# Moving the copy of the maxima row from ScalarE to VectorE, right behind the negation, in an attention and mixture-of-experts kernel

## The chip, the cores and the metric

The kernel runs on one core of a Trainium2 chip. The metric is the device time of one execution in microseconds (us). TensorE (PE, with its weight loads written PEld), VectorE (DVE), ScalarE (ACT), GpSimd (POOL) and SyncE (SP, which only issues DMAs here) each run their own instruction stream in order and meet through semaphores.

## What is computed

The reference is one adaLN transformer block on an input of 8 batches x 1024 positions x 256 columns in float32. Cut to what matters here:

```
h = layernorm(x) * (1 + ca) + sa
proj = einsum('bpv,havn->bhapn', h, w_qkv)          # 16 heads, 64 columns each
scores = einsum('bhqn,bhkn->bhqk', q, k) / 8         # 1024 x 1024 per batch and head
attn = softmax(scores, axis=-1)                      # uses the maximum of each row of scores
x = x + ga * (einsum('bhqk,bhkn->bqhn', attn, v).reshape(b, p, h * n) @ w_o)
h = layernorm(x) * (1 + cb) + sb
x = x + gb * experts(h)                              # 8 experts, the 512 best tokens each
```

## The kernel before

**Stages.** `attention_phase` comes first and takes nearly all of the time; `ffn_phase` (routing and the experts) follows and is not touched. The attention runs over G = 128 groups g, one for each pair of batch and head. Around a group's own scores it prepares the next two groups: while the exponentials of group g are made, the maxima of the scores of group g + 1 are found, and the projections of g + 1 (second half) and g + 2 (first half) are made.

**One group.** `project(g, h)` (L932) writes q and k of half h of the 1024 positions into one PSUM bank, `ms_ps`: q on partitions 0 to 63, k on partitions 64 to 127. Each is split into a high and a low part, so that products of rounded operands give float32 accuracy. ScalarE makes the high parts (`high_q`, L508, and `high_k`, L512), VectorE the low ones by subtraction (`lows`, L664 and L666), which also frees `ms_ps` for the next use. `max_tile` (L954) computes approximate scores, 128 queries at a time, into `max_ps` (two PSUM banks), and VectorE reduces each half of them (`reduce_max`, L681). After the eighth tile `negate` (L685) makes the negated row maxima of all 1024 queries, 128 partitions x 8. `max_row` (L961) turns these into one row of 1024 numbers in partition 0 of `max_ps` with 8 small matmuls against the identity. That row is copied into partition 64 of the operand tile `q_lc` (`crow`, L516), next to the low part of q in partitions 0 to 63.

**Scores.** A tile of 128 keys x 1024 queries is made in two passes into `st_ps`: `scores_first` (L969) multiplies the high parts, and `scores_last` (L977) multiplies `k_h1` with `q_lc`. Partition 64 of `k_h1` holds ones, so the second pass also adds the row of negated maxima to the scores. ScalarE then takes the exponential (L537) and a float16 high part of it (L543), GpSimd the low part (L459), and `weighted` (L998, L1003) multiplies these by v.

**What sets the order.** Every engine's stream is written out by hand. At the end of group g, TensorE runs `max_tile(g + 1, 7)`, `project(g + 2, 0)`, `max_row(g + 1)`, then of the next group the first passes of tiles 0 and 1 and the second passes of tiles 0 and 1. The second pass of tile 0 waits for `crow_ok` (L975), which the copy of the row raises. It is the only wait on `crow_ok`. ScalarE's stream at that place is `phi_tile(8g + 7)` (L543), `high_q(g + 2, 0)`, `crow(g + 1)`, `high_k(g + 2, 0)`, and then the exponential of tile 0 of the next group. VectorE's is `negate(g + 1)`, then `lows(g + 2, 0)`, which waits for `high_k(g + 2, 0)`. SyncE's `double_q` and `double_k` copy high parts to other partitions and wait for the high copies, not for the row.

Of the kernel before, what the change touches and what calls it, by code (L numbers as in the profile page):

```python
# [12 lines left out]
ACT = mybir.ActivationFunctionType  # L13
# [47 lines left out]
def attention_phase(nc, k):  # L61
    B, P, D, H, N, E = k["B"], k["P"], k["D"], k["H"], k["N"], k["E"]
# [4 lines left out]
    G = B * H  # L67
# [107 lines left out]
    with ExitStack() as ctx:  # L175
# [325 lines left out]
        @block.scalar  # L501
        def _(act):
            act.wait_ge(const_ld, 16 * N_CONST)
            nc.scalar.activation(sig_t[:], c_t[:], ACT.Exp, scale=-1.0).then_inc(c_exp, 1)

            def high_q(g, h):
                act.wait_ge(ms_full, filled("P", g, h))
                nc.scalar.activation(q_hh[g % 2][0:N, half_cols(h)], ms_ps[0:N, :], ACT.Copy).then_inc(high_ok, 1)  # L508

            def high_k(g, h):  # L510
                act.wait_ge(ms_full, filled("P", g, h))
                nc.scalar.activation(k_hl[g % 2][0:N, half_cols(h)], ms_ps[N:2 * N, :], ACT.Copy).then_inc(high_ok, 1)  # L512

            def crow(g):
                act.wait_ge(crow_mm, g + 1)
                nc.scalar.activation(q_lc[g % 2][N:N + 1, :], max_ps[0:1, :], ACT.Copy).then_inc(crow_ok, 1)  # L516

            def value_high(gi, f):
                act.wait_ge(ms_full, filled("V", gi, f))
                if gi >= 2:  # L520
                    act.wait_ge(pv_mm, 4 * HG * (gi - 1))
                nc.scalar.activation(v_all[gi % 2][:, 2 * f:2 * f + 2, :, 0:N],  # L522
                                     ms_ps[:].rearrange("p (k h n) -> p k h n", k=2, n=N), ACT.Copy).then_inc(vhi_ok, 1)

            def heads_turned(pg, half):
                act.wait_ge(ms_full, filled("T", pg, half))
                nc.scalar.activation(heads_t[:, pg % NP, half_cols(half)], ms_ps[:], ACT.Copy).then_inc(ms_free, 2)  # L527

            def h2_turned(b, a, kt):
                act.wait_ge(ms_full, filled("H", b, a, kt))  # L530
                nc.scalar.activation(h2_t[:, kt, :], ms_ps[:], ACT.Copy).then_inc(ms_free, 2)

            def exp_tile(n):
                act.wait_ge(st_mm, n + 1)
                if n >= RB:
                    act.wait_ge(plo_ok, n - RB + 1)
                nc.scalar.activation(prob[:, n % RB, :], st_ps[n % 2][:], ACT.Exp, scale=SCALE).then_inc(exp_ok, 1)  # L537

            def phi_tile(n):
                if n >= RP:  # L540
                    act.wait_ge(pv_mm, 4 * ((n - RP) // NQ + 1))
                act.wait_ge(exp_ok, n + 1)
                nc.scalar.activation(p_hi[:, n % RP, :], prob[:, n % RB, :], ACT.Copy).then_inc(phi_ok, 1)  # L543

            for h in range(2):
                high_q(0, h)
                high_k(0, h)
            for f in range(4):
                value_high(0, f)
            high_q(1, 0)  # L550
            crow(0)
            high_k(1, 0)
            act.wait_ge(mods_st, 32)
            for g in range(G):
                n = g * NQ
                exp_tile(n)
                phi_tile(n)
                exp_tile(n + 1)
                if g + 1 < G:
                    high_q(g + 1, 1)  # L560
                    high_k(g + 1, 1)
                phi_tile(n + 1)
                for j in (2, 3):
                    exp_tile(n + j)
                    phi_tile(n + j)
                if turned_early(g) is not None:
                    heads_turned(turned_early(g), 1)
                if routed(g):
                    h2_turned(*routed(g), 0)
                if values_first(g):  # L570
                    value_high(*values_first(g))
                exp_tile(n + 4)
                phi_tile(n + 4)
                if values_second(g):
                    value_high(*values_second(g))
                if routed(g):
                    h2_turned(*routed(g), 1)
                for j in (5, 6):
                    exp_tile(n + j)
                    phi_tile(n + j)  # L580
                if turned_late(g) is not None:
                    heads_turned(turned_late(g), 0)
                exp_tile(n + 7)
                phi_tile(n + 7)
                if g + 2 < G:
                    high_q(g + 2, 0)
                if g + 1 < G:
                    crow(g + 1)
                if g + 2 < G:
                    high_k(g + 2, 0)  # L590
            heads_turned(G // 2 - 1, 0)
            heads_turned(G // 2 - 1, 1)
            for a in range(2):
                h2_turned(B - 1, a, 0)
                h2_turned(B - 1, a, 1)

        @block.vector
        def _(dve):
# [72 lines left out]
            def value_low(gi, f):  # L671
                n_values[0] += 1
                dve.wait_ge(vhi_ok, n_values[0])
                nc.vector.tensor_tensor(v_all[gi % 2][:, 2 * f:2 * f + 2, :, N + 1:2 * N + 1],
                                        ms_ps[:].rearrange("p (k h n) -> p k h n", k=2, n=N),
                                        v_all[gi % 2][:, 2 * f:2 * f + 2, :, 0:N], ALU.subtract).then_inc(ms_free, 2)
# [6 lines left out]
            def negate(g):  # L683
                dve.wait_ge(max_red, (g + 1) * (2 * NQ))
                nc.vector.tensor_reduce(neg_max[:], row_max[:], AX.X, ALU.max, negate=True).then_inc(neg_ok, 1)  # L685

            def collect(g, p):
                m = 4 * g + p
# [97 lines left out]
            for f in range(4):  # L786
                reduce_max(0, 2 * f)
                reduce_max(0, 2 * f + 1)
                if f == 3:
                    negate(0)  # L790
                value_low(0, f)
            lows(1, 0)

            for g in range(G):
                b, t = divmod(g, H)
                more = g + 1 < G
                if g > 0:
                    collect(g - 1, 0)
                if b + 1 < B:
                    if t in (2, 3):  # L800
                        stats_of_x(b + 1, t - 2)
                    if t == 4:
                        moments_of_x()
                    if t in (5, 6):
                        norm_of_x(b + 1, t - 5)
                if b > 0:
                    if t in (6, 10):
                        moments_of_x1((t - 6) // 4)
                    if t in (7, 11):
                        h2_rows(b - 1, (t - 7) // 4)  # L810
                if more:
                    lows(g + 1, 1)
                if g > 0:
                    collect(g - 1, 1)
                if more:
                    reduce_max(g + 1, 0)
                if next_norm(g):
                    modulate(next_norm(g), 0)
                if g > 0:
                    collect(g - 1, 2)  # L820
                if more:
                    reduce_max(g + 1, 1)
                if values_first(g):
                    value_low(*values_first(g))
                if next_norm(g):
                    modulate(next_norm(g), 1)
                if g > 0:
                    collect(g - 1, 3)
                if more:
                    reduce_max(g + 1, 2)  # L830
                if values_second(g):
                    value_low(*values_second(g))
                if next_norm(g):
                    modulate(next_norm(g), 2)
                if more:
                    reduce_max(g + 1, 3)
                if projected_out(g):
                    add_out(*projected_out(g))
                if more:
                    reduce_max(g + 1, 4)  # L840
                    reduce_max(g + 1, 5)
                if next_norm(g):
                    modulate(next_norm(g), 3)
                if routed(g):
                    add_bias(*routed(g))
                if more:
                    reduce_max(g + 1, 6)
                    reduce_max(g + 1, 7)
                    negate(g + 1)
                if g + 2 < G:  # L850
                    lows(g + 2, 0)
            for p in range(4):
# [776 lines left out]
```

## Time and profile before

| what | value |
|---|---|
| median of 3 runs | 4261.96 us (4253.81 to 4263.45) |
| the profiled execution | 4262.43 us |
| its span in the trace | 4260.5 us |
| groups of the attention | 128 |
| busy share PE / DVE / ACT / POOL | 89% / 61% / 66% / 61% |
| granted TensorE clock, mean | 0.957 |

The span runs from the first to the last instruction; the execution's own time is 1.9 us longer. Busy shares are means over the whole span. A wait of one engine matters for the end only if the others do not wait for something else anyway, so the stretch around the changed instruction is read row by row.

### The profile page before, as it was taken

What the parts mean: (1) busy time and instruction counts of PE and PEld (TensorE: products, weight loads), DVE (VectorE), ACT (ScalarE), POOL (GpSimd) and SP (SyncE); (2) the same over time, 40 slices, a digit from 0 to 9 for tenths busy, and PEclk for the clock granted to TensorE, in tenths of its full rate; (3) what the DMA queues carried; (4) which work ended last, traced back from release to release, by engine and by line L of the source; (5) the groups of instructions that cost most, each with busy time, mean ns of one, the idle gap of its engine ahead of it and who ended that gap; (6) DMA issues with size and microseconds to landing.
All of it is one profiled execution on the core that took longest, in us unless ns stands there. A gap on an engine that the chain in (4) does not pass through costs nothing. (4 is left out here: it accounts for less than half of the span.)

```text
span 4260.5 us, 74359 instructions
## 1 busy us (share of the span) xinstructions
PE 3795.4 (89%) x29213; PEld 2780.9 (65%) x29214; DVE 2617.1 (61%) x4979; ACT 2817.3 (66%) x3155; POOL 2601.6 (61%) x1689
## 2 busy tenths in 40 slices
PE   6999998999989998999999998999899999982587
PEld 3666766676666766677666766677676666661465
DVE  5665667655656566655666566656756556635564
ACT  2777776677767776677766776777767776650244
POOL 2777666666656666666666665666666666651264
PEclk8999999999999999999999999999999999995799
DMA  2111111111111111111111111111111111102143
GB/s 51 43 28 33 31 43 32 38 37 39 28 30 46 38 27 33 35 36 43 27 43 33 36 31 29 45 28 41 31 39 37 32 25 36 34 25 59 49 114 83
DMA packets 192365, 167.15 MB, mean 39 GB/s; under 512 B 106768, under 2 KB 162072, under 8 KB 192032
## 3 DMA queue, kind: packets, MB, share of 16 engines
q1 hardware_dynamic: 184352, 149.86, 14.0%
q0 software_dynamic: 7680, 12.72, 1.5%
q8 instruction: 225, 3.69, 0.4%
q14 instruction: 108, 0.88, 0.1%
HBM read 74.13 MB, written 21.29 MB: 22 GB/s over the span
## 5 line engine op out<-in xcount | busy, mean ns | idle before, releaser
L459 POOL TENSOR_TENSOR p_lo<-prob,p_hi 128x1024 f16<-128x1024 f32 x1024 | 2196.9, 2146 | 1269.3 <-ACT p_hi L543 1267.5
L681 DVE TENSOR_REDUCE row_max<-max_ps 128x1 f32<-128x512 f32 x2048 | 1311.7, 683 | 143.6 <-PE max_ps L954 138.8
L537 ACT ACTIVATE prob<-st_ps 128x1024 f32<-128x1024 f32 x1024 | 1045.3, 1021 | 499.1 <-PE st_ps L977 496.0
L543 ACT ACTIVATE p_hi<-prob 128x1024 f16<-128x1024 f32 x1024 | 1080.7, 1055 | 83.5 <-ACT prob L537 1.9
L954 PE MATMUL max_ps<-k_hl,q_hh 128*128 128x512 f32 x2048 | 818.6, 454 | 171.1 <-DVE k_hl L666 99.9
L969 PE MATMUL st_ps<-q_hh,k_hl 128*128 128x512 f32 x2048 | 724.4, 445 | 0.0
L998 PE MATMUL pv_ps<-v_all,p_hi 128*128 128x129 f16 x8192 | 651.9, 224 | 5.2 <-ACT p_hi L543 3.4
L977 PE MATMUL st_ps<-q_lc,k_h 128*128 128x512 f32 x2048 | 631.7, 400 | 18.7 <-ACT q_lc L516 6.5
L954 PEld LDWEIGHTS max_ps<-k_hl,q_hh 128*128 128x128 f32 x2048 | 370.0, 193 | 405.1 <-DVE row_max L681 239.6
L998 PEld LDWEIGHTS pv_ps<-v_all,p_hi 128*128 128x128 f16 x8192 | 492.5, 99 | 124.9 <-issue 109.4
L664 DVE TENSOR_TENSOR q_lc<-ms_ps,q_hh 64x512 fp32r<-64x512 f32 x256 | 174.4, 681 | 559.8 <-ACT k_hl L512 559.8
L932 PE MATMUL ms_ps<-h_t,wqk 128*128 128x512 f32 x1024 | 497.7, 609 | 6.0 <-DVE k_hl L666 3.5
L977 PEld LDWEIGHTS st_ps<-q_lc,k_h 128*128 128x128 f32 x2048 | 376.7, 189 | 149.9 <-issue 70.6
L969 PEld LDWEIGHTS st_ps<-q_hh,k_hl 128*128 128x128 f32 x2048 | 365.9, 190 | 120.2 <-issue 60.5
L694 DVE TENSOR_REDUCE pv_sum<-pv_ps 128x128 f32<-128x256 f32 x512 | 217.5, 425 | 339.3 <-PE pv_ps L1003 335.0
L1003 PE MATMUL pv_ps<-v_all,p_lo 128*128 128x65 f16 x8192 | 422.1, 194 | 1.6 <-POOL p_lo L459 1.6
L1003 PEld LDWEIGHTS pv_ps<-v_all,p_lo 128*128 128x128 f16 x8192 | 351.5, 99 | 1.8 <-POOL p_lo L459 1.8
L940 PE MATMUL ms_ps<-wv_sb,h_t 128*128 128x256 f32 x1024 | 254.1, 392 | 44.0 <-ACT heads_t L527 32.3
L932 PEld LDWEIGHTS ms_ps<-h_t,wqk 128*128 128x128 f32 x1024 | 185.9, 192 | 143.1 <-issue 125.0
L522 ACT ACTIVATE v_all<-ms_ps 128x512 f16<-128x512 f32 x128 | 76.6, 598 | 285.4 <-PE ms_ps L940 285.4
L940 PEld LDWEIGHTS ms_ps<-wv_sb,h_t 128*128 128x128 f32 x1024 | 194.5, 194 | 95.5 <-ACT heads_t L527 49.6
L923 PE MATMUL ms_ps<-wo_sb,heads_t 128*128 128x256 f32 x1024 | 244.0, 381 | 12.9 <-DVEq L705 6.1
(182 smaller groups left out, 3293.1 us busy)
## 6 DMA issues: line engine op xcount, KB each, us to landing
q_hh<-q_hh SPq DMA_DIRECT2D x256, 128.0 KB, 2.2
k_h<-k_hl SPq DMA_DIRECT2D x128, 256.0 KB, 2.9
wqk<-in_L_attn_w_qkv_dram SPq DMA_DIRECT2D x256, 64.0 KB, 2.1
w_sb<-in_L_ffn_w_dram SPq DMA_DIRECT2D x16, 1024.0 KB, 6.5
xin<-in_L_attn_inputs_dram SPq DMA_DIRECT2D x8, 1024.0 KB, 6.2
wo_sb<-in_L_attn_w_o_dram SPq DMA_DIRECT2D x16, 512.0 KB, 4.5
x_sb<-in_L_attn_inputs_dram SPq DMA_DIRECT2D x16, 512.0 KB, 4.0
out_dram<-x_sb SPq DMA_DIRECT2D x16, 512.0 KB, 3.6
```

The lines of the kernel that those rows point to most:

```text
L459: nc.gpsimd.tensor_tensor(p_lo[:, n % RP, :], prob[:, n % RB, :], p_hi[:, n % RP, :], ALU.subtract).then_inc(plo_ok, 1)
L537: nc.scalar.activation(prob[:, n % RB, :], st_ps[n % 2][:], ACT.Exp, scale=SCALE).then_inc(exp_ok, 1)
L543: nc.scalar.activation(p_hi[:, n % RP, :], prob[:, n % RB, :], ACT.Copy).then_inc(phi_ok, 1)
L681: nc.vector.tensor_reduce(row_max[:, i, h:h + 1], max_ps[:, half_cols(h)], AX.X, ALU.max).then_inc(max_red, 1)
L923: mm = nc.tensor.matmul(ms_ps[:, 0:D], heads_t[:, a * (NP // 2) + i, tile_cols(q)], wo_sb[:, a, i, :], start=(i == 0), stop=(i == NP // 2 ...
L932: mm = nc.tensor.matmul(ms_ps[:], wqk[g % 2][:, kt].rearrange("p a n -> p (a n)"), h_t[:, kt, half_cols(h)], start=(kt == 0), stop=(kt == ...
L940: mm = nc.tensor.matmul(ms_ps[:, i * HG * N:(i + 1) * HG * N], h_t[:, kt, tile_cols(2 * f + i)], wv_sb[:, kt, (gi % 4) * HG:(gi % 4 + 1) * ...
L954: mm = nc.tensor.matmul(max_ps[:, half_cols(h)], q_hh[u][:, tile_cols(i)], k_hl[u][:, half_cols(h)], start=True, stop=True)
L969: nc.tensor.matmul(st_ps[j % 2][:, half_cols(h)], k_hl[g % 2][:, tile_cols(j)], q_hh[g % 2][:, half_cols(h)], start=True, stop=False)
L977: mm = nc.tensor.matmul(st_ps[j % 2][:, half_cols(h)], k_h1[g % 2][:, tile_cols(j)], q_lc[g % 2][:, half_cols(h)], start=False, stop=True)
L998: nc.tensor.matmul(o, p_hi[:, (n + kb) % RP, tile_cols(q)], v_all[gi % 2][:, kb, g % HG, 0:VHI], start=(kb == 0), stop=False)
L1003: mm = nc.tensor.matmul(o[:, 0:VLO], p_lo[:, (n + kb) % RP, tile_cols(q)], v_all[gi % 2][:, kb, g % HG, 0:VLO], start=False, stop=(kb == N ...
```

## The change

The function `crow` moves from ScalarE's stream into VectorE's, and it becomes a plain tensor copy with the same operands: the same row of 1 x 1024 float32 in PSUM is read, the same row of `q_lc` is written, and `crow_mm` is waited for and `crow_ok` raised as before. On VectorE it stands right behind `negate(g + 1)` and ahead of `lows(g + 2, 0)`. On ScalarE `high_k(g + 2, 0)` now follows `high_q(g + 2, 0)` directly. TensorE's, GpSimd's and SyncE's streams are unchanged.

```diff
-            def crow(g):
-                act.wait_ge(crow_mm, g + 1)
-                nc.scalar.activation(q_lc[g % 2][N:N + 1, :], max_ps[0:1, :], ACT.Copy).then_inc(crow_ok, 1)
-
...
             high_q(1, 0)
-            crow(0)
             high_k(1, 0)
...
                 if g + 2 < G:
                     high_q(g + 2, 0)
-                if g + 1 < G:
-                    crow(g + 1)
                 if g + 2 < G:
                     high_k(g + 2, 0)
...
+            def crow(g):
+                dve.wait_ge(crow_mm, g + 1)
+                nc.vector.tensor_copy(q_lc[g % 2][N:N + 1, :], max_ps[0:1, :]).then_inc(crow_ok, 1)
...
                 value_low(0, f)
+            crow(0)
             lows(1, 0)
...
                     negate(g + 1)
+                    crow(g + 1)
                 if g + 2 < G:
                     lows(g + 2, 0)
```

## Rows read from the trace of the kernel before

**Rows 1.** The page's first part: span, and busy us, share, instructions by engine.

```profile
span 4260.5 us, 74359 instructions
PE 3795.4 (89%) x29213; PEld 2780.9 (65%) x29214; DVE 2617.1 (61%) x4979; ACT 2817.3 (66%) x3155; POOL 2601.6 (61%) x1689
```

**Rows 2.** Timeline of PE, one group boundary: start, length, engine, line, operation.

```profile
1213.62 0.61 PE L961 MATMUL max_ps<-ident_bf,neg_max 128*1 128x128 bf16 x8
1214.16 1.21 PE L969 MATMUL st_ps<-q_hh,k_hl 128*128 128x512 f32 x4
1215.50 1.16 PE L977 MATMUL st_ps<-q_lc,k_h 128*128 128x512 f32 x4
```

**Rows 3.** Timeline of ACT, the same boundary.

```profile
1213.72 0.59 ACT L508 ACTIVATE q_hh<-ms_ps 64x512 fp32r<-64x512 f32 x1
1214.34 1.02 ACT L516 ACTIVATE q_lc<-max_ps 1x1024 fp32r<-1x1024 f32 x1
1215.38 0.59 ACT L512 ACTIVATE k_hl<-ms_ps 64x512 fp32r<-64x512 f32 x1
1216.24 1.02 ACT L537 ACTIVATE prob<-st_ps 128x1024 f32<-128x1024 f32 x1 [0.26 <-PE st_ps L977]
```

**Rows 4.** Timeline of DVE and POOL, the same boundary.

```profile
1213.10 0.17 DVE L685 TENSOR_REDUCE neg_max<-row_max 128x8 bf16<-128x16 f32 x1
1216.01 0.68 DVE L664 TENSOR_TENSOR q_lc<-ms_ps,q_hh 64x512 fp32r<-64x512 f32 x1 [2.74 <-ACT k_hl L512]
1216.72 0.69 DVE L666 TENSOR_TENSOR k_hl<-ms_ps,k_hl 64x512 fp32r<-64x512 f32 x1
1218.10 0.42 DVE L694 TENSOR_REDUCE pv_sum<-pv_ps 128x128 f32<-128x256 f32 x1 [0.69 <-PE pv_ps L1003]
...
1213.80 2.14 POOL L459 TENSOR_TENSOR p_lo<-prob,p_hi 128x1024 f16<-128x1024 f32 x1 [1.49 <-ACT p_hi L543]
1218.49 2.14 POOL L459 TENSOR_TENSOR p_lo<-prob,p_hi 128x1024 f16<-128x1024 f32 x1 [2.55 <-ACT p_hi L543]
```

**Rows 5.** Timeline of PE, a tile of scores earlier in the group.

```profile
1206.81 0.62 PE L969 MATMUL st_ps<-q_hh,k_hl 128*128 128x512 f32 x2
1207.26 0.61 PE L977 MATMUL st_ps<-q_lc,k_h 128*128 128x512 f32 x2
```

**Rows 6.** Waits, whole run: who waited for whom, us, times, longest.

```profile
PEld st_ps L977 <- issue: 70.6, 128, 0.7
PE st_ps L977 <- ACT q_lc L516: 6.5, 42, 0.3
PE ms_ps L932 <- DVE k_hl L666: 3.5, 2, 2.7
```

**Rows 7.** Source view of the copy: duration ns min/median/max, first and last start.

```profile
L516 ACT ACTIVATE q_lc<-max_ps x128: 1012/1014/1016, 83.6 to 3777.5; 1x1024 fp32r<-1x1024 f32 x128
```

**Rows 8.** Timeline at another boundary, PE and ACT.

```profile
2122.61 0.61 PE L961 MATMUL max_ps<-ident_bf,neg_max 128*1 128x128 bf16 x8
2123.15 1.20 PE L969 MATMUL st_ps<-q_hh,k_hl 128*128 128x512 f32 x4
2124.49 0.71 PE L977 MATMUL st_ps<-q_lc,k_h 128*128 128x512 f32 x2
...
2123.34 1.01 ACT L516 ACTIVATE q_lc<-max_ps 1x1024 fp32r<-1x1024 f32 x1
```

**Rows 9.** Source views: VectorE's copies of float32 out of PSUM.

```profile
L1456 DVE COPY id_f<-c_ps x8: 211/212/213, 3977.3 to 4184.4; 16x64 f32<-16x64 f32 x8
L743 DVE COPY p_hi<-st_ps x1: 405/405/405, 27.5 to 27.5; 8x256 f32<-8x256 f32 x1
L1415 DVE COPY tot<-a_ps x2: 679/685/691, 3954.6 to 3955.2; 128x512 f32<-128x512 f32 x2
```

**Rows 10.** Source view: a VectorE reduction of 1024 columns of PSUM.

```profile
L761 DVE TENSOR_REDUCE top_w<-max_ps x1: 1202/1202/1202, 31.8 to 31.8; 128x1 f32<-128x1024 f32 x1
```

**Rows 11.** Timeline: a PE result and the VectorE instruction that waited for it.

```profile
1204.62 1.89 PE L923 MATMUL ms_ps<-wo_sb,heads_t 128*128 128x256 f32 x8
1206.54 0.42 DVE L703 TENSOR_TENSOR x_sb<-ms_ps,x_sb 128x256 f32<-128x256 f32 x1 [1.01 <-PE ms_ps L923]
```

**Rows 12.** Source views: VectorE instructions with one tensor operand, from PSUM, from SBUF.

```profile
L658 DVE TENSOR_SCALAR h_t<-ms_ps,mod_t x32: 798/801/811, 33.6 to 3307.0; 128x512 f32<-128x512 f32 x32
L652 DVE TENSOR_SCALAR xin<-xin,mean,rstd x64: 397/402/2266, 24.9 to 3047.6; 128x256 f32<-128x256 f32 x64
```

**Rows 13.** Table by stretch: us, busy us of each engine, granted clock, DMA share.

```profile
1214.00:1216.00 2.00, 1.87 (x11) 1.20 (x8) 0.00 (x0) 1.93 (x3) 1.94 (x1) 1.00 0.27 60
```

## The prediction

> **What bounds the kernel now.** I start at the page: PE is busy 89% of the span, every other engine 66% or less [rows 1], so the first question of any edit is whether it moves a PE instruction. The edit touches one instruction that occurs 128 times, once per group [rows 7], and the whole answer lies in the 5 us around it. I read the timelines of PE, ACT, DVE and POOL over one boundary between groups.
>
> PE ends the eight small matmuls that make the row at 1213.62 + 0.61 = 1214.23, and the first passes of two score tiles at 1214.16 + 1.21 = 1215.37; the second pass starts at 1215.50 [rows 2]. ACT ends the high part of q at 1213.72 + 0.59 = 1214.31, starts the copy of the row at 1214.34 and ends it at 1215.36 [rows 3]. So the second pass starts 0.14 behind the end of the copy. Is it the copy that holds it, or PE's own pace? In an undisturbed tile the second pass starts before the modelled end of the first: 1207.26 against 1206.81 + 0.62 = 1207.43, that is 0.17 earlier [rows 5]. At the boundary it starts 0.13 later. The difference, 0.30 us, is time in which PE stands still for the copy. The waits list names only 42 such cases, 6.5 us in all, but its row for the weight loads of the same line, "issue", has 128 cases, 70.6 us in all (0.55 each) and none over 0.7 [rows 6]: the wait on the copy is an instruction of PE's sequencer, so the list doesn't give it to ACT. 128 is the number of groups. Another boundary, 900 us later, has the same figures: the copy ends at 2123.34 + 1.01 = 2124.35, the second pass starts at 2124.49, 0.14 later [rows 8].
>
> At this point everybody waits for PE: ACT's next exponential waited 0.26 us for the second pass [rows 3], DVE's next sum waited 0.69 us for PE, POOL waited 2.55 us for ACT [rows 4]. What comes later in the group starts from these. **The end of the copy is a point through which every group passes**, and each 0.1 us there is worth 128 x 0.1 = 12.8 us, in either direction, though a gain stops at the 0.30 us that PE stands still.
>
> **The change part by part.**
>
> *ACT loses the copy.* 128 x 1.014 us = 130 us of ACT time go [rows 7]. It brings `high_k` forward from 1215.38 to about 1214.34, but the next thing on ACT is the exponential that waits for PE's second pass, with 0.26 us of idle time already [rows 3]. ACT will idle some 1.3 us there instead. Gain on the path: none. The copies of q and k by DMA are not moved: the one that could be issued at this place waits for `high_q`, which stays where it is.
>
> *DVE gains the copy.* After the negation, at 1213.10 + 0.17 = 1213.27, DVE was idle 2.74 us until `high_k` was there [rows 4]. The wait for `crow_mm` now blocks it from 1213.27 until the row is made at 1214.23; queued behind it are only the two subtractions of `lows`, which could not start before 1214.34 + 0.59 = 1214.93 in any case. Cost of the wait itself: none.
>
> *When does the copy start?* On ACT it started 1214.34 - 1214.23 = 0.11 behind the row, because `high_q` was in front of it [rows 2, 3]. A free DVE starts sooner: an instruction that waited for PE's result of 1204.62 + 1.89 = 1206.51 started at 1206.54, 0.03 later [rows 11]; with rounding I take 0.04. That is a gain of 0.07 us.
>
> *How long does it take?* No row shows VectorE copying 1024 columns. The nearest are its copies of float32 out of PSUM: 64 columns in 0.212 us, 256 in 0.405, 512 in 0.685 [rows 9]; the number of partitions (16, 8, 128) doesn't show in them, so one partition should not be cheaper. From 64 to 256 the slope is 1.005 ns a column, which gives 0.405 + 768 x 0.001005 = 1.18 us at 1024. From 256 to 512 it is 1.094, which gives 0.685 + 512 x 0.001094 = 1.25. A reduction that reads exactly 1024 columns of this same PSUM tile took 1.202 [rows 10]. I take 1.21, close to the last, which has the right length and source; the bounds are 1.18 and 1.25. On ACT the same copy took 1.014 [rows 7]. That is a loss of 0.20 us.
>
> *Sum for one group.* The copy ends at 1214.23 + 0.04 + 1.21 = 1215.48 instead of 1215.36: 0.12 us later. PE's second pass, 0.14 behind it, starts at 1215.62 instead of 1215.50. Over 128 groups 128 x 0.12 = **15.4 us slower**. With the bounds for the copy it is 128 x 0.09 = 11.5 to 128 x 0.16 = 20.5.
>
> The Trainium skill, "VectorE: DVE Perf Modes", section "The TRN2 errata — SBUF-src ops pay a fixed extra latency per instruction", speaks against this change too: it prices PSUM to SBUF at 120 + columns cycles at 0.96 GHz on VectorE and at 172 + columns at 1.2 GHz on ScalarE. As an estimate from that page this is 1.19 against 1.00 us for 1024 columns, and 0.19 - 0.07 = 0.12 us a group, the same sum; the trace agrees, with 1.014 us on ACT [rows 7] and 1.202 for the nearest work on DVE [rows 10].
>
> *DVE behind the copy.* `high_k` is ready at 1214.93, so `lows` starts at 1215.51 behind the copy, 0.50 before its old 1216.01, and ends at about 1216.91 instead of 1217.41. What waits for it on PE is the next projection: `L932 <- DVE k_hl` is 3.5 us in 2 cases over the whole run [rows 6], so at most 3.5 us can come back. DVE's next sum waited for PE with 0.69 us to spare and will have 1.3 [rows 4]: cover enough, and it would be gone only if the copy took over 1.8 us longer than forecast.
>
> *PE's clock.* It was 1.00 over the boundary [rows 13], the higher of its two levels (2.4 GHz). PE's pause there grows from 0.30 to 0.42 us. I cost that at nothing; no row shows a fall of the clock behind a pause of this size.
>
> The profiled execution took 4262.43 us against a median of 4261.96, so they can be compared directly. 4262.4 + 15.4 = 4277.8, and from the median 4277.4; a little may come back through `lows`. **Forecast: 4277 us.**
>
> **The rivals.**
>
> *1. VectorE copies faster than I think, and the kernel gets faster.* If a copy from PSUM moved two columns a cycle, as L652 seems to from SBUF (256 columns in 0.402 us with two per-partition operands, where L658 takes 0.801 for 512 from PSUM) [rows 12], it would take about 0.14 (what 64 columns in 0.212 us leave as a fixed part, at some 1.04 ns a column [rows 9]) + 512 x 0.00104 = 0.67 us. It would end at 1214.94, and PE would run on at its own pace: a gain of the whole 0.30 us a group, 128 x 0.30 = 38 us, or 4224. The point from which the sign turns is a copy of 1215.36 - 1214.27 = 1.09 us. Against it: 512 columns from PSUM took 0.685, which is one column at a time and no row from PSUM shows less [rows 9]. Chance 5%, and 2% for a small gain by something I don't see.
>
> *2. The delay is swallowed.* Later in the group PE or DVE may wait for something that doesn't start from this point, a DMA or POOL; then 4262 to 4270. For it speaks that PE is idle 11% of the span. Against it, ACT, DVE and POOL all wait here, directly or through ACT, for PE [rows 3, 4], so nothing of this group runs ahead of it. Chance 14%, for anything from no effect to just over half of the sum.
>
> *3. The copy waits for GpSimd.* POOL runs its subtraction from 1213.80 to 1215.94, right across the place where the copy would be [rows 4], and L652, whose source lies in SBUF, has a median of 0.402 but a maximum of 2.266 us [rows 12]. If the copy were held until POOL is done it would end at 1215.94 + 1.21 = 1217.15, 1.79 later, 128 x 1.79 = 229 us: 4491. Against it: L658, which also has one tensor operand but reads it from PSUM, stays within 798 to 811 ns in 32 cases [rows 12]. The Trainium skill, "SBUF — State Buffer", section "SBUF: two separate sides", states such an exclusive hold of a shared port pair for VectorE in a two-port mode; by the row on L658 a PSUM source stays out of it. Chance 3%.
>
> *4. The edit doesn't do what it says.* If DVE reached the copy later than the row, the start would be set by DVE's own work. The negation feeds the row, so it is always done first, and nothing stands between the two. Excluded.
>
> **How the numbers follow.** Forecast with its own range 4270 to 4284: 76%. Swallowed: 14%. Faster: 7%. Held by POOL: 3%. The range is 4264 to 4284: it takes in the bounds of the copy's length (4273 to 4283) and half of the swallowed case, and leaves out the fast copy and the POOL case. About 0.2% of the time, 8.5 us, is what a measurement of this kernel can tell from no change. Slower by more: 76 + 3 and 1 of case 2 = 80%. Within: 13%. Faster by more: 7%.
>
> **What would show each step.** In the changed profile the copy is a DVE row of 1.18 to 1.25 us, 128 times, starting about 0.04 behind the end of L961; PE's second pass starts about 0.14 behind its end and about 1.39 behind the end of L961 (now 1.27); `high_k` follows `high_q` directly; DVE's `lows` starts about 0.5 earlier; ACT is idle over 1 us before its exponential; the weight loads' "issue" wait of L977 grows from 0.55 to about 0.67 a group. A copy under 1.09 us, or a later stage of the group that becomes shorter by what this one gains, would make the prediction wrong.

## The result and the profile after

The changed kernel takes 4281.74 us (median of 5 runs, 4278.87 to 4286.52) against 4262.15 for the kernel before (5 runs, 4253.81 to 4270.88): a ratio of 1.0046, 95% interval 1.0029 to 1.0062. It is slower. The forecast was 4277. The profiled execution took 4282.49 us, 20.1 more than that of before. A later repeat of the same kernel (below) gave 4279.95 and 1.0038 (1.0023 to 1.0053).

The page of the changed kernel begins:

```profile
span 4280.6 us, 74359 instructions
PE 3800.4 (89%) x29213; PEld 2785.2 (65%) x29214; DVE 2772.7 (65%) x5107; ACT 2687.8 (63%) x3027; POOL 2601.4 (61%) x1689
```

Against [rows 1], ACT lost 128 instructions and 129.5 us, DVE gained 128 and 155.6. PE has the same instructions, and its busy time differs by 5 us of 3800. The boundary between two groups, the same one as in [rows 2 to 4], in the timelines of PE, ACT, DVE and POOL (start, length, engine, line, operation, idle time before it and what ended it):

```profile
1220.69 0.61 PE L960 MATMUL max_ps<-ident_bf,neg_max 128*1 128x128 bf16 x8
1221.23 1.19 PE L968 MATMUL st_ps<-q_hh,k_hl 128*128 128x512 f32 x4
1222.70 1.17 PE L976 MATMUL st_ps<-q_lc,k_h 128*128 128x512 f32 x4 [0.28 <-DVE q_lc L682]
...
1220.80 0.59 ACT L508 ACTIVATE q_hh<-ms_ps 64x512 fp32r<-64x512 f32 x1
1221.41 0.59 ACT L512 ACTIVATE k_hl<-ms_ps 64x512 fp32r<-64x512 f32 x1
1223.43 1.02 ACT L533 ACTIVATE prob<-st_ps 128x1024 f32<-128x1024 f32 x1 [1.42 <-PE st_ps L976]
...
1221.34 1.22 DVE L682 CAST q_lc<-max_ps 1x1024 fp32r<-1x1024 f32 x1 [1.00 <-PE max_ps L960]
1222.58 0.68 DVE L657 TENSOR_TENSOR q_lc<-ms_ps,q_hh 64x512 fp32r<-64x512 f32 x1
1225.31 0.42 DVE L691 TENSOR_REDUCE pv_sum<-pv_ps 128x128 f32<-128x256 f32 x1 [1.31 <-PE pv_ps L1002]
...
1220.86 2.14 POOL L459 TENSOR_TENSOR p_lo<-prob,p_hi 128x1024 f16<-128x1024 f32 x1 [1.45 <-ACT p_hi L539]
```

The row's matmuls end at 1221.30, the copy starts at 1221.34 and ends at 1222.56, and PE's second pass starts at 1222.70. That is 1.40 us behind the end of the row, where it was 1215.50 - 1214.23 = 1.27 [rows 2]: 0.13 us later. POOL works right across the copy, which doesn't feel it. It is so in all 128 groups: the second pass starts 1.397 to 1.400 behind the row in nine of ten of them, where it was 1.271 to 1.275. The source view of the copy and the waits of the whole run:

```profile
L682 DVE CAST q_lc<-max_ps x128: 1215/1216/1217, 81.9 to 3797.3; 1x1024 fp32r<-1x1024 f32 x128
```

```profile
PEld st_ps L976 <- issue: 86.8, 128, 0.7
PE st_ps L976 <- DVE q_lc L682: 35.0, 128, 0.3
PE ms_ps L931 <- DVE k_hl L659: 2.9, 2, 2.7
```

The "issue" wait went from 0.55 to 86.8 / 128 = 0.68 us a group [rows 6]. The projection's wait for the low part of k (2.9 us in 2 cases, 3.5 before) is as small as it was.

**A ruler for one group.** Each group has one negation, so the distance between two negations is the length of a group. In two executions of the same kernel (before, and its repeat e8 below) 88 of the 127 such distances agree within 0.03 us. Against before, the median of the 127 differences, group by group, is +0.126 us for the changed kernel. 127 x 0.126 = 16.0 us of the 20.1 are this even part; the other 4 lie in groups whose length changes from one execution to the next as well (last section). In the tables below "a group" is this median. One group shows it, in rows of DVE of the kernel before and of the changed one:

```profile
506.19 0.17 DVE L685 TENSOR_REDUCE neg_max<-row_max 128x8 bf16<-128x16 f32 x1
534.63 0.17 DVE L685 TENSOR_REDUCE neg_max<-row_max 128x8 bf16<-128x16 f32 x1
```

```profile
507.90 0.17 DVE L678 TENSOR_REDUCE neg_max<-row_max 128x8 bf16<-128x16 f32 x1
536.48 0.17 DVE L678 TENSOR_REDUCE neg_max<-row_max 128x8 bf16<-128x16 f32 x1
```

It took 28.44 us before and 28.58 after.

### The profile page after: what moved, and what is told of

The parts are those of the page before. It is cut to its first block and busy times, and to the rows that moved or that the text cites. A ratio compares the mean times of both kernels' runs of the same rounds, so it can differ in the third digit from the quotient of the medians.

```text
span 4280.6 us, 74359 instructions
## 1 busy us (share of the span) xinstructions
PE 3800.4 (89%) x29213; PEld 2785.2 (65%) x29214; DVE 2772.7 (65%) x5107; ACT 2687.8 (63%) x3027; POOL 2601.4 (61%) x1689
## 5 line engine op out<-in xcount | busy, mean ns | idle before, releaser
L976 PEld LDWEIGHTS st_ps<-q_lc,k_h 128*128 128x128 f32 x2048 | 377.9, 189 | 166.4 <-issue 86.8
```

Of the source, the lines that this page charges most:

```text
L976: mm = nc.tensor.matmul(st_ps[j % 2][:, half_cols(h)], k_h1[g % 2][:, tile_cols(j)], q_lc[g % 2][:, half_cols(h)], start=False, stop=True)
```

## The experiments

The theory: the moment at which the copy of the row ends sets the length of every group, in both directions. Its rivals: that a delay there is partly swallowed; that VectorE's load or ScalarE's new order does the harm; that the freed ScalarE time gives something back. All figures in one table; the kernel before took 4265.89 beside the first four and 4261.75 beside the last four. Where an edit below moves the copy inside the loop over the groups, the copy for the first group, ahead of the loop, moves with it:

| kernel | median us | ratio to before, 95% | a group, us |
|---|---|---|---|
| e1, row split between ScalarE and VectorE | 4203.19 | 0.9856 (0.9841 to 0.9872) | -0.383 |
| e2, on ScalarE behind the high part of k | 4337.44 | 1.0175 (1.0159 to 1.0192) | +0.617 |
| e3, on VectorE in two halves | 4249.70 | 0.9967 (0.9954 to 0.9980) | -0.096 |
| e4, changed kernel, ScalarE kept busy | 4279.49 | 1.0044 (1.0029 to 1.0058) | +0.133 |
| e5, on ScalarE ahead of the high part of q | 4264.57 | 1.0002 (0.9993 to 1.0011) | +0.126 |
| e6, changed kernel, 256 numbers more | 4321.26 | 1.0138 (1.0116 to 1.0160) | +0.552 |
| e7, changed kernel again | 4279.95 | 1.0038 (1.0023 to 1.0053) | +0.129 |
| e8, kernel before again (one execution) | 4261.17 | | -0.001 |

### e1: each engine copies half of the row

```diff
 (ScalarE, at the old place)
-                nc.scalar.activation(q_lc[g % 2][N:N + 1, :], max_ps[0:1, :], ACT.Copy).then_inc(crow_ok, 1)
+                nc.scalar.activation(q_lc[g % 2][N:N + 1, half_cols(0)], max_ps[0:1, half_cols(0)], ACT.Copy).then_inc(crow_ok, 1)
 (VectorE, behind the negation)
+                dve.wait_ge(crow_mm, g + 1)
+                nc.vector.tensor_copy(q_lc[g % 2][N:N + 1, half_cols(1)], max_ps[0:1, half_cols(1)]).then_inc(crow_ok, 1)
 (TensorE)
-                    pe.wait_ge(crow_ok, g + 1)
+                    pe.wait_ge(crow_ok, 2 * g + 2)
```

> ScalarE copies the first 512 numbers of the row at its old place, VectorE the other 512 behind the negation; TensorE waits for both. Theory (the end of the copy holds TensorE, up to the 0.30 us that it stood still before): both halves end about 0.45 us earlier than the whole copy of before, TensorE's second pass starts at its own pace, about 1.08 us behind the end of the row's matmuls (before 1.27), PE's pause is gone, and the time falls by about 128 x 0.29 = 37 us against before, to some 4225 us. If the gain were not capped by PE's own pace it would be 128 x 0.42 = 54 us. Rival (the slowing of the changed kernel comes from VectorE being held in the copy, or from the new order on ScalarE, not from when the copy ends): VectorE is still occupied and the time stays at or above before, 4262 or more.

4203.19 us, 1.44% faster than before: the rival is out, since VectorE copies here too. The gain is larger than the theory's 37 us. PE's timeline at the same boundary:

```profile
1194.90 0.61 PE L967 MATMUL max_ps<-ident_bf,neg_max 128*1 128x128 bf16 x8
1195.44 1.20 PE L975 MATMUL st_ps<-q_hh,k_hl 128*128 128x512 f32 x4
1196.48 1.08 PE L983 MATMUL st_ps<-q_lc,k_h 128*128 128x512 f32 x4
1197.40 0.63 PE L1004 MATMUL pv_ps<-v_all,p_hi 128*128 128x129 f16 x8
```

and the source views of the two halves:

```profile
L689 DVE CAST q_lc<-max_ps x128: 681/682/684, 83.0 to 3715.1; 1x512 fp32r<-1x512 f32 x128
L516 ACT ACTIVATE q_lc<-max_ps x128: 584/586/590, 83.1 to 3715.1; 1x512 fp32r<-1x512 f32 x128
```

The second pass starts 1196.48 - 1195.51 = 0.97 behind the row, 0.30 earlier than before, at PE's own pace: this is the pause as it was read. But the four matmuls of the pass now take 1.08 us instead of 1.16 [rows 2]. Likewise the next line starts 0.92 behind the start of the pass, and 1.01 in the changed kernel, whose row for it is

```profile
1223.71 0.63 PE L997 MATMUL pv_ps<-v_all,p_hi 128*128 128x129 f16 x8
```

Behind a pause PE needs 0.08 us more for the pass; all of it lies in the first of the four matmuls (last section). So a group is worth 0.38, as the ruler says, and 127 x 0.383 = 49 us. The two spans differ by 58.1; the other 9 are left for the last section.

### e2: the copy 0.6 us later, on ScalarE

```diff
                 if g + 2 < G:
                     high_q(g + 2, 0)
+                    high_k(g + 2, 0)
                 if g + 1 < G:
                     crow(g + 1)
-                if g + 2 < G:
-                    high_k(g + 2, 0)
```

> The copy stays on ScalarE but goes behind the high part of k, 0.62 us later. Theory: TensorE's second pass starts 0.62 us later in each of 128 groups, 128 x 0.62 = 79 us, to some 4341 us. Rival (a delay at this place is partly swallowed later in the group): well under 79 us; if only the difference in VectorE's work mattered, no change at all.

4337.44 us, 1.0175 of before, or 72 us; a group grows by 0.617, the 0.62 that was expected. ACT's timeline shows the new order:

```profile
1233.13 0.59 ACT L508 ACTIVATE q_hh<-ms_ps 64x512 fp32r<-64x512 f32 x1
1233.74 0.60 ACT L512 ACTIVATE k_hl<-ms_ps 64x512 fp32r<-64x512 f32 x1
1234.36 1.01 ACT L516 ACTIVATE q_lc<-max_ps 1x1024 fp32r<-1x1024 f32 x1
1236.25 1.02 ACT L537 ACTIVATE prob<-st_ps 128x1024 f32<-128x1024 f32 x1 [0.88 <-PE st_ps L976]
```

VectorE has no copy here at all and the time is far above before: what counts is when the copy ends, not who makes it. In the ordinary groups nothing is swallowed.

### e3: VectorE copies the row in two halves

```diff
                 dve.wait_ge(crow_mm, g + 1)
-                nc.vector.tensor_copy(q_lc[g % 2][N:N + 1, :], max_ps[0:1, :]).then_inc(crow_ok, 1)
+                for h in range(2):
+                    nc.vector.tensor_copy(q_lc[g % 2][N:N + 1, half_cols(h)], max_ps[0:1, half_cols(h)]).then_inc(crow_ok, 1)
 (TensorE, scores_last)
-                    pe.wait_ge(crow_ok, g + 1)
                 for h in range(2):
+                    if j == 0:
+                        pe.wait_ge(crow_ok, 2 * g + h + 1)
```

> VectorE copies the whole row as in the changed kernel, but in two instructions of 512 numbers, and TensorE's first matmul of the second pass waits for the first alone, its second for both. Theory: the first matmul starts at TensorE's own pace and the second about 0.28 us earlier than in the changed kernel, 0.16 us earlier than before: 4262 - 20 = 4242 us, between 4235 and 4250. Rival (VectorE's total work at this place matters, which grows by some 0.1 us a group): 4282 us or more.

4249.70 us, 0.9967 of before and some 30 us less than the changed kernel, though VectorE works a little longer. In the timelines (PE, DVE, PE, PEld):

```profile
1201.68 0.61 PE L961 MATMUL max_ps<-ident_bf,neg_max 128*1 128x128 bf16 x8
...
1202.33 1.28 DVE L683 CAST q_lc<-max_ps 1x512 fp32r<-1x512 f32 x2 [0.99 <-PE max_ps L961]
...
1203.26 1.37 PE L978 MATMUL st_ps<-q_lc,k_h 128*128 128x512 f32 x4
...
1203.66 0.53 PEld L978 LDWEIGHTS st_ps<-q_lc,k_h 128*128 128x128 f32 x3 [0.35 <-DVE q_lc L683]
```

The pass starts at PE's own pace, 0.97 behind the row (1202.29), 0.30 earlier than before. Inside it PE waits 0.35 us for the second half, so it takes 1.37 us instead of 1.16 [rows 2]: 0.21 are given back and 0.09 stay; the ruler says 0.096. The expectation had 0.16. It counted the wait for the second half, but not that the pause inside the pass has its own restart, as e1 shows it for the old pause.

### e4: the changed kernel with ScalarE kept busy

```diff
                 if g + 2 < G:
                     high_q(g + 2, 0)
+                    nc.scalar.activation(spare[:, 0:HALF], ms_ps[0:1, :], ACT.Copy)
+                    nc.scalar.activation(spare[:, HALF:704], ms_ps[0:1, 0:192], ACT.Copy)
                 if g + 2 < G:
                     high_k(g + 2, 0)
```

> The changed kernel, with ScalarE given two copies of 512 and 192 numbers into an unused tile where its copy of the row used to be, so that the high part of k comes as late as before. Theory (the earlier high part of k brings nothing and costs nothing): the time of the changed kernel, 4278 to 4284 us. Rival (the freed ScalarE time gives something back, as through an earlier release of the projection's bank): some us slower than the changed kernel; or, if the new order did the harm, near 4262.

4279.49 us and +0.133 a group, against +0.126 and +0.129 in the two profiles of the changed kernel. On ACT and PE:

```profile
1214.10 0.59 ACT L513 ACTIVATE k_hl<-ms_ps 64x512 fp32r<-64x512 f32 x1
...
1212.70 0.61 PE L963 MATMUL max_ps<-ident_bf,neg_max 128*1 128x128 bf16 x8
```

The high part of k starts 0.79 behind the row, where it was 0.11 in the changed kernel, 0.68 later, and nothing changes. In the kernel before it was 1215.38 - 1214.23 = 1.15 [rows 2, 3], so the two copies give back 0.68 of the 1.04 us and not all of it, as was meant. Over that stretch the earlier high part gives nothing and costs nothing.

### e5: ScalarE copies the row first

```diff
-                if g + 2 < G:
-                    high_q(g + 2, 0)
                 if g + 1 < G:
                     crow(g + 1)
                 if g + 2 < G:
+                    high_q(g + 2, 0)
                     high_k(g + 2, 0)
```

> The copy stays on ScalarE but goes ahead of the high part of q, so that it starts as soon as the row is there. This takes the changed kernel's earlier start (0.07 us) without VectorE's longer copy. Theory, if the end of the copy is all that matters: 128 x 0.08 = 10 us faster than before, about 4252. But both high copies now follow it (1.2 us), so ScalarE comes free for the exponential of the next group only about 3.24 us behind the negation, where it started at 2.97: 0.3 us late. If that counts in the groups in which ScalarE's exponentials are the next limit (about half), the gain turns into a loss of about 64 x 0.3 - 10 = 9 us, some 4271; if in all, 4290.

4264.57 us, 1.0002 of before (0.9993 to 1.0011): no difference. Its timelines of PE, PEld, DVE and ACT:

```profile
2126.18 1.19 PE L968 MATMUL st_ps<-q_hh,k_hl 128*128 128x512 f32 x4
2127.44 1.16 PE L976 MATMUL st_ps<-q_lc,k_h 128*128 128x512 f32 x4
...
2129.55 0.33 PEld L1002 LDWEIGHTS pv_ps<-v_all,p_lo 128*128 128x128 f16 x8
2130.03 0.30 PEld L931 LDWEIGHTS ms_ps<-h_t,wqk 128*128 128x128 f32 x2
...
2129.28 0.69 DVE L665 TENSOR_TENSOR k_hl<-ms_ps,k_hl 64x512 fp32r<-64x512 f32 x1
...
2127.94 0.59 ACT L512 ACTIVATE k_hl<-ms_ps 64x512 fp32r<-64x512 f32 x1
2128.56 1.02 ACT L537 ACTIVATE prob<-st_ps 128x1024 f32<-128x1024 f32 x1
```

and the same loads of PEld in the kernel before:

```profile
1217.60 0.34 PEld L1003 LDWEIGHTS pv_ps<-v_all,p_lo 128*128 128x128 f16 x8
1217.88 0.30 PEld L932 LDWEIGHTS ms_ps<-h_t,wqk 128*128 128x128 f32 x2
```

The second pass does start earlier: 1.26 behind the start of the first pass instead of 1.34 [rows 2]. But the high part of k is some 0.5 us later, and with it VectorE's subtraction, which ends at 2129.97. The weights of the next projection, which needs the bank that it frees, are loaded at 2130.03, right behind that and 0.48 behind the start of the loads ahead of them; in the kernel before it was 1217.88 - 1217.60 = 0.28. So PE gains 0.08 and loses 0.20, and a group grows by 0.126. The exponential also starts 0.3 later, as the expectation had it, but PE meets the wait for the bank first. Why the total stays level although ordinary groups grow is taken up in the last section.

### e6: 256 numbers more on VectorE

```diff
                 dve.wait_ge(crow_mm, g + 1)
+                nc.vector.tensor_copy(spare[:, 0:256], max_ps[0:1, 0:256])
                 nc.vector.tensor_copy(q_lc[g % 2][N:N + 1, :], max_ps[0:1, :]).then_inc(crow_ok, 1)
```

> The changed kernel with one more VectorE copy, of 256 numbers of the row into an unused tile, ahead of the copy. Theory: the copy ends 0.35 to 0.42 us later and so does TensorE's second pass: 45 to 54 us more than the changed kernel, 4325 to 4335. Rival (VectorE has idle time there, so more work on it is free; or the delay is swallowed): within 10 us of the changed kernel.

4321.26 us, 40 to 41 above the changed kernel. The extra copy puts off the real one by 0.42 us, and a group grows by 0.552 - 0.127 = 0.425. 127 x 0.425 is 54 us; the rest of the total didn't arrive, as in e2 (78 from the ruler, 72 in the medians), which the last section takes up. The rival, that work in VectorE's idle time is free, is out. In its rows (DVE):

```profile
2126.53 0.41 DVE L683 CAST spare<-max_ps 1x256 f16<-1x256 f32 x1 [0.99 <-PE max_ps L962]
2126.95 1.22 DVE L684 CAST q_lc<-max_ps 1x1024 fp32r<-1x1024 f32 x1
...
2130.92 0.42 DVE L693 TENSOR_REDUCE pv_sum<-pv_ps 128x128 f32<-128x256 f32 x1 [1.31 <-PE pv_ps L1004]
```

### e7 and e8: both kernels again

> The changed kernel again, for a closer figure and for a second profile. By the uniform shift of 0.126 us a group it is 16 us slower than before (1.0038), against 20 us between the two profiled executions. Theory for the other 4 us: TensorE's lower clock fell in more of the groups that have a long VectorE stage, by chance of the execution; then this profile has another number of such stretches and the difference of the medians lies nearer 16. Rival: the change itself costs these groups more; then the same groups are longer again by the same amounts.

> The kernel before again, for a second profile: how much do groups with a long VectorE stage differ between two executions of the same program? Theory: by 1 to 3 us each, either way, with the clock; all other groups agree within 0.03 us.

The changed kernel gave 4279.95 us and 1.0038. Its profile has a span of 4275.9 us, 15.4 more than the 4260.5 of before, where the first had 20.1 more; ordinary groups have +0.129 again. So the even part is a property of the change, and the other 4 us of the first profile are not.

## Why the prediction was right, and where it was not

**The pause at the copy, in every group.** Shown. e2, e6 and the changed kernel move the end of the copy, by +0.62 (e2), +0.55 (e6) and +0.126 (the changed kernel) in the median of the 128 boundaries, and the groups follow by +0.617, +0.552 and +0.126; e3, which lets the pass begin on half of the row, goes to -0.096. The point sets the length only as long as nothing else is later: in e5 the copy ends 0.08 earlier and a group still grows by 0.126, because the bank for the projection then comes free too late.

**Rivals 1 and 2.** Both are out. The copy takes 1.216 us, above the 1.09 at which the sign would turn, and the even part of the delay reaches the end of the group in full.

**Start of the copy, 0.04 behind the row.** Measured 0.04.

**Length of the copy, 1.21 us, bounds 1.18 to 1.25.** Measured 1.216 in all 128 cases, within 1 ns. The reduction over the same 1024 columns was the right neighbour.

**Sum, 0.12 us a group, 15.4 us.** Measured 0.126, 16 us. The medians lie 19.6 and 18.2 us apart, and both intervals (12 to 26, and 10 to 23 us) hold 16. The 15.4 of the sum is a little low against both; what the medians have beyond 16 lies in groups that differ from execution to execution.

**ScalarE's side brings nothing.** Shown by e4, for 0.68 of the 1.04 us by which the high part of k comes earlier. ACT idles 1.42 us ahead of the exponential; the forecast had 1.3.

**VectorE's side.** `lows` starts 1.28 us behind the row instead of 1.78, as forecast. Here one step of the prediction failed: it said that the cover of the work behind the copy would be gone if the copy took over 1.8 us longer. In e6 the copy ends 0.42 later than in the changed kernel, and DVE's next sum still waits 1.31 us for PE, the same as without it. PE waits for the same copy, so both move together and the cover doesn't shrink with its length. It shrinks with the moment of the high part of k, and there the nearest one who waits is not that sum but the projection: in the kernel before `lows` ended at 1217.41 [rows 4] and the weights were loaded at 1217.88 (e5). That cover of 0.47 is the one that e5 used up.

**"A gain stops at 0.30 us".** The size is off: with the pause gone a group gains 0.38, because the pass behind a pause takes 0.08 more as well. The rival of a fast copy was therefore priced at 38 us where e1 shows 49 from ordinary groups alone and 63 between the medians. The direction of the change doesn't hang on it.

**PE's clock, costed at nothing.** No difference shows for the changed kernel: its mean granted clock was 0.955 to 0.958 in 11 executions, that of the kernel before 0.955 to 0.958 in the 17 beside e5 to e8. For some of the experiments it isn't nothing (last section).

**Rival 3, GpSimd.** Out: the copy takes 1215 to 1217 ns with POOL's subtraction running beside it. The Trainium skill, "SBUF — State Buffer", section "SBUF: two separate sides", has VectorE share a port pair with GpSimd only in a two-port mode or with two operands in SBUF; this trace agrees for a source in PSUM. The Trainium skill, "VectorE: DVE Perf Modes", section "The TRN2 errata — SBUF-src ops pay a fixed extra latency per instruction", prices a VectorE copy from PSUM to SBUF at 120 + columns cycles at 0.96 GHz. As an estimate from that page this is 1.19 us for 1024 columns, where 1.216 was measured.

## What to carry to other kernels

An engine with idle time is no free place for a copy if another engine stands still until the copy ends: price the start and the length of the moved instruction against each other, 0.07 us gained and 0.20 lost here. A short copy on such a point can be split between two engines that both have room: 0.59 and 0.68 us side by side in place of 1.01 or 1.22 made this kernel 1.4% faster than before. And a wait that the list gives to "issue", as many times as there are groups, can be a wait of the sequencer for a semaphore; the distance between the releasing and the waiting row settles it.

## What the runs showed of the hardware

**A pause costs more than its length.** Behind a pause of 0.30 us the next four matmuls of 512 columns took 1.16 us, without it (e1) 1.08; the granted clock was 1.00 over both stretches, as [rows 13] and this table by stretch of e1 have it:

```profile
1194.00:1198.00 4.00, 4.00 (x32) 2.54 (x31) 2.31 (x5) 3.63 (x5) 2.14 (x1) 1.00 0.22 51
```

All of the 0.08 lies in the first of the four, which takes 0.467 us in the median of the 128 boundaries of before and 0.392 in e1. Its rows, and those of its weight load, first the kernel before, then e1:

```profile
1215.47 0.19 PEld L977 LDWEIGHTS st_ps<-q_lc,k_h 128*128 128x128 f32 x1 [0.54 <-issue]
1215.50 0.47 PE L977 MATMUL st_ps<-q_lc,k_h 128*128 128x512 f32 x1
```

```profile
1196.35 0.19 PEld L983 LDWEIGHTS st_ps<-q_lc,k_h 128*128 128x128 f32 x1
1196.48 0.39 PE L983 MATMUL st_ps<-q_lc,k_h 128*128 128x512 f32 x1
```

Behind the pause the load starts only 0.03 ahead of its matmul; in e1 it starts 0.13 ahead, under the matmuls of the first pass. That the late load is what makes the matmul longer is read from these rows and wasn't tried by itself.

**The length of a copy is very even.** 128 copies on VectorE differ by 2 ns, and those of one partition cost as much as the rows of 128: 512 numbers take 0.682, as [rows 9] have it with 0.685.

**Some groups differ from execution to execution, with TensorE's clock.** About a third of the groups differ by more than 0.03 us between two executions of one kernel, some of them by 1.5 to 3 us; most of the large ones lie where VectorE has a normalization between its other work (the 7th to the 14th group of a batch). The table by stretch for one such group (length, busy us of PE, PEld, DVE, ACT, POOL, granted clock, DMA), first the kernel before, then its repeat e8:

```profile
1808.03:1838.25 30.22, 28.69 (x237) 21.97 (x236) 16.24 (x32) 21.98 (x26) 20.80 (x13) 1.00 0.16 40
```

```profile
1805.49:1837.22 31.73, 30.22 (x237) 23.33 (x236) 16.24 (x33) 22.00 (x26) 20.78 (x13) 0.95 0.15 38
```

and another in the changed kernel, then its repeat e7:

```profile
1151.56:1184.53 32.97, 29.63 (x213) 21.59 (x212) 23.34 (x45) 19.78 (x23) 18.53 (x12) 0.90 0.14 36
```

```profile
1151.72:1181.74 30.02, 26.66 (x214) 19.22 (x212) 23.25 (x44) 19.77 (x23) 18.47 (x12) 1.00 0.15 40
```

DVE, ACT and POOL do the same work in the same time; only PE's differs, with the share of the stretch that it spent at the lower of its two clock levels (1.2 and 2.4 GHz). The longer execution of the first pair spent 3.4 us there and took 1.51 us more; that of the second spent 6.8 and took 2.95 more. The shorter ones spent none.

**The same time at the lower level goes with most of what the ruler left over.** The totals of the experiments depart from 127 times their rulers, between medians by 4 us in e3, 3 in e4, 7 in e2, 11 in e6, 13 in e5 and 14 in e1, all of these to the better; the changed kernel departs by 4 and 2 us to the worse. From the clock and the negations of each profile, between the first and the last negation: the time that PE was at the lower level, and the sum of the 127 differences against before less 127 times their median.

| profile | at the lower level, us | left over by the ruler, us |
|---|---|---|
| changed kernel | 153.0 | +4.3 |
| before | 149.8 | |
| e8, before again | 146.8 | +0.9 |
| e7, changed kernel again | 139.9 | -2.0 |
| e3 | 136.5 | -4.8 |
| e4 | 129.7 | -6.1 |
| e1 | 122.4 | -14.5 |
| e6 | 119.2 | -14.0 |
| e2 | 116.1 | -12.2 |
| e5 | 108.5 | -16.3 |

Each us less at the lower level goes with some 0.4 us less time, about as in the two pairs above. So e5 stays level because its ordinary groups lose 16 us while PE spends 41 us less at the lower level than before, and this is no chance of one execution: the mean granted clock was 0.959 to 0.962 in all 12 executions of e5, and 0.955 to 0.958 in the 17 of the kernel before beside them. In e1 the clock makes up some 11 of the 14.5 us; its whole span is only 58.1 shorter, as the part behind the last negation took 4 us more there. Why an edit of some tenths of a us a group changes in how many groups the clock falls wasn't tried and stays open.
